# Softmax reciprocals widened by VectorE and turned by two transposes, in place of selector matmuls

**Profiler page.** One profiled execution on the slowest core, in us unless ns is written; L12 is line 12 of the kernel. 1 busy time (PEld: TensorE's weight loads), 2 busy tenths in 40 slices (PEclk: granted clock), 3 DMA queues, 4 the chain that ended last, 5 costly groups with the idle time before them and its releaser, 6 DMA issues.

```text
span 1613.2 us, 35120 instructions
## 1 busy us (share of the span) xinstructions
PE 1539.4 (95%) x11936; PEld 1313.5 (81%) x11936; DVE 1239.3 (77%) x4564; ACT 892.6 (55%) x2948; POOL 212.5 (13%) x286
## 2 busy tenths in 40 slices
PE   2999999999999999869999999999999999999998
PEld 2788888888888888747888888888888888888887
DVE  3799999999999999846777667667766766776664
ACT  2888888888888888823333332333333233333332
POOL 3222222222222222000000000000000000000000
PEclk9899999999999999969999999999999999999999
DMA  1000000000000000000000000000000000000000
GB/s 52 20 24 23 24 23 23 23 23 23 24 23 24 23 24 23 6 8 1 14 14 1 14 14 14 1 14 14 1 14 14 14 1 14 14 14 1 14 14 13
DMA packets 19472, 25.78 MB, mean 16 GB/s; under 512 B 3360, under 2 KB 17088, under 8 KB 19168
## 3 DMA queue, kind: packets, MB, share of 16 engines
q1 hardware_dynamic: 14176, 14.63, 3.0%
q0 software_dynamic: 5120, 8.92, 2.2%
HBM read 15.15 MB, written 8.39 MB: 15 GB/s over the span
## 4 chain that ended last, share of the span: by engine, by line
PE 53%; DVE 3%; ACT 0%; issue 0%; POOL 0%; DVEq 0%; POOLq 0%
PE out_ps L907 16%; PE gate_ps L894 16%; PE up_ps L894 16%; PE combine_ps L888 2%; PE misc_ps L865 1%; PE misc_ps L857 1%; PE misc_ps L880 0%; DVE hid L1096 0%; PE misc_ps L872 0%; DVE hid_lo L1103 0%; ACT hid_hi L1203 0%; DVE beats L1057 0%; DVE rank L1058 0%; DVE ties L1056 0%; DVE stats L961 0%
## 5 line engine op out<-in xcount | busy, mean ns | idle before, releaser
L639 ACT ACTIVATE probs<-probs,neg_max 128x128 f32<-128x128 f32 x1024 | 396.4, 391 | 23.3 <-DVE recip L464 15.2
L1203 ACT ACTIVATE hid_hi<-hid 128x512 fp32r<-128x512 f32 x192 | 121.3, 632 | 316.1 <-DVE hid L1096 316.1
L1198 ACT ACTIVATE silu<-gate_ps 128x512 f32<-128x512 f32 x192 | 115.0, 599 | 251.0 <-PE gate_ps L894 250.8
L894 PE MATMUL up_ps<-xT,ffn_hi 128*128 128x512 f32 x768 | 242.1, 396 | 0.0
L894 PE MATMUL gate_ps<-xT,ffn_hi 128*128 128x512 f32 x768 | 241.8, 396 | 0.0
L456 DVE CUSTOM_DVE_ANT_0 probs<-scores_ps,mask 128x128 f32<-128x128 f32 x1024 | 228.1, 281 | 10.2 <-issue 10.2
L907 PE MATMUL out_ps<-ffn_hi,hid_hi 128*128 128x256 f32 x768 | 220.8, 288 | 1.0 <-DVE hid_lo L1103 1.0
L907 PE MATMUL out_ps<-ffn_lo,hid_hi 128*128 128x256 f32 x768 | 215.0, 280 | 0.0
L907 PE MATMUL out_ps<-ffn_hi,hid_lo 128*128 128x256 f32 x768 | 214.6, 279 | 0.0
L639 ACT ACTIVATION_READ_ACCUMULATOR probs<-probs,neg_max 128x1 f32 x1024 | 194.3, 190 | 0.0
L1103 DVE TENSOR_TENSOR hid_lo<-hid,hid_hi 128x512 fp32r<-128x512 f32 x192 | 132.8, 691 | 60.9 <-ACT hid_hi L1203 50.1
(11 more groups left out here) (126 smaller groups left out, 2647.6 us busy)
## 6 DMA issues: line engine op xcount, KB each, us to landing
out<-h SPq DMA_DIRECT2D x16, 512.0 KB, 2.9
piece<-in_ffn_w SPq DMA_DIRECT2D x32, 144.0 KB, 2.2
probs<-in_attn_w SPq DMA_DIRECT2D x1, 1024.0 KB, 5.5
emb_rows<-in_emb,idx_pair POOLq DMA_INDIRECT x64
a_rows<-in_lora_a,idx_pair POOLq DMA_INDIRECT x64
router_raw<-in_router SPq DMA_DIRECT2D x1, 128.0 KB, 2.1
expert_sel_raw<-in_sel SPq DMA_DIRECT2D x1, 128.0 KB, 2.2
ident<-in_ident SPq DMA_DIRECT2D x1, 64.0 KB, 2.0
```

Of the source, the lines that this page charges most:

```text
L639: last = nc.scalar.activation(probs[:, j, :], probs[:, j, :], ACT.Exp, bias=neg_max[:, j:j + 1], scale=-1.0, accum_out=sums[:, j:j + 1])
L894: mm = nc.tensor.matmul(ps[:], w[a][:, k, c * P:(c + 1) * P], xT[:, parity, b, k, :], start=(k == 0 and n == 0), stop=(k == KC - 1 and n = ...
L1198: nc.scalar.activation(silu[:, p % 2, :], gate_ps[p % 2][:], ACT.Silu).then_inc(silu_done, 1)
L1203: nc.scalar.activation(hid_hi[:, p % 2, :], hid[:, p % 2, :], ACT.Copy).then_inc(hid_hi_done, 1)
```

**Old kernel.**

| | before |
|---|---|
| median of 3 runs | 1614.72 us |
| profiled execution: its time, its span | 1614.9 us, 1613.2 us |
| busy in 400 to 500 us: PE, DVE, ACT | 97.69, 93.51, 89.27 us |
| granted TensorE clock there | 1.00 |
| reciprocal of an a sequence: start, duration; its transpose's start | 414.80, 0.24; 415.20 us |
| copy of the turned reciprocals (`recip_T`, 16x128) | 268 ns |
| four transposes of `xn` in one go | 0.66 us |

**Task.**

```python
h = W[x] + scale * (A[x] @ B)
n = layernorm(h)
q, k, v = (proj(w) for w in (q_heads, k_heads, v_heads))     # (batch, head, position, 16)
scores = einsum('bhqd,bhkd->bhqk', q, k) * scale
attn = softmax(where(causal, -inf, scores), axis=-1)
out = einsum('bhqk,bhkd->bhqd', attn, v)
h = h + out.transpose(0, 2, 1, 3).reshape(B, S, D_MODEL) @ output_proj.T
```

**Patch.** VectorE still inverts the 128x16 sums, and then copies each reciprocal 16 times along the row, into 128x256. TensorE transposes the two halves straight into the place in `attn_ps` where the selector matmuls wrote. The 16-row copy, the selector matmuls, the selector's load and the zeroing of `recip` go. The sums are stored in the order of heads instead of that of slots.

```diff
+def head(j):
+    return 8 * (j // 2 % 2) + 2 * (j // 4) + j % 2
...
-        nc.gpsimd.memset(recip[:], 0.0).then_inc(zeros_set, 1)
...
         def turn_recip(n):          # TensorE
-            pe.wait_ge(recip_done, n + 1)
+            pe.wait_ge(recip_wide_out, n + 1)
             need(pe, added, n)
-            nc.tensor.transpose(attn_ps[:, D:D + P], recip[:], ident[:]).then_inc(recip_turned, 1)
+            for c in range(KC):
+                mm = nc.tensor.transpose(attn_ps[:, D + c * P:D + (c + 1) * P], recip_wide[:, c * P:(c + 1) * P],
+                                         ident[:])
+            mm.then_inc(recip_turned, 1)
 
         def attend(n, s):
 
-            pe.wait_ge(recip_T_out, n + 1)
             pe.wait_ge(turn_even_out, 2 * n + 2)
             pe.wait_ge(turn_odd_out, 2 * n + 2)
-            for c in range(KC):
-                nc.tensor.matmul(attn_ps[:, D + c * P:D + (c + 1) * P], head_sel[:, c, :], recip_T[:],
-                                 start=True, stop=True)
...
         def invert_sums(n):         # VectorE
             dve.wait_ge(exps, 4 * n + 4)
+            nc.vector.reciprocal(recip[:], sums[:]).then_inc(recip_done, 1)
+            dve.wait_ge(recip_done, n + 1)
             need(dve, recip_turned, n)
-            nc.vector.reciprocal(recip[:, 0:HEADS], sums[:]).then_inc(recip_done, 1)
-
-        def turn_recip(n):
-            dve.wait_ge(recip_turned, n + 1)
-            need(dve, attn_done, n)
-            nc.vector.tensor_copy(recip_T[:], attn_ps[0:HEADS, D:D + P]).then_inc(recip_T_out, 1)
+            nc.vector.tensor_copy(recip_wide[:].rearrange("p (h d) -> p h d", d=DK),
+                                  recip[:].unsqueeze(2).to_broadcast([P, HEADS, DK])).then_inc(recip_wide_out, 1)
...
             copy_turned(a, 3)
-            turn_recip(a)
             mask_scores(b, 2, 3)
...
             invert_sums(b)
             copy_turned(b, 3)
-            turn_recip(b)
...
-                                            scale=-1.0, accum_out=sums[:, j:j + 1])
+                                            scale=-1.0, accum_out=sums[:, head(j):head(j) + 1])
```

More of the change, by code:

```diff
@@ L110, in attention_block @@
     parity = sb("parity", [P, 2])
-    head_sel = sb("head_sel", [HEADS, KC, P])
     idx = sb("idx", [P, SEQS], I32)
@@ L135, in attention_block @@
     sums = sb("sums", [P, HEADS])
-    recip = sb("recip", [P, P])
-    recip_T = sb("recip_T", [HEADS, P])
+    recip = sb("recip", [P, HEADS])
+    recip_wide = sb("recip_wide", [P, D])
     recip_rows = sb("recip_rows", [P, KC * P])
@@ L159, in attention_block @@
     q_done, k_done, out_done = sem("q_done"), sem("k_done"), sem("out_done")
-    masked, turn_odd_out, recip_done, recip_T_out = sem("masked"), sem("turn_odd_out"), sem("recip_done"), sem("recip_T_out")
+    masked, turn_odd_out, recip_done, recip_wide_out = (sem("masked"), sem("turn_odd_out"), sem("recip_done"),
+                                                        sem("recip_wide_out"))
     recip_rows_out, attn_normed, attn_hi, attn_lo = sem("recip_rows_out"), sem("attn_normed"), sem("attn_hi"), sem("attn_lo")
@@ L183, in _ @@
         sp.dma_start(parity[:], const_d[:, P:P + 2]).then_inc(const_in, 16)
-        sp.dma_start(head_sel[:], const_d[0:HEADS, P + 2:P + 2 + KC * P].rearrange("h (c m) -> h c m", c=KC)
-                     ).then_inc(const_in, 16)
         sp.dma_start(piece[:], ffn_w_d[:, 0:PIECE]).then_inc(piece_in, 16)
@@ L222, in _ @@
         nc.gpsimd.memset(v_wide[:], 0.0).then_inc(zeros_set, 1)
-        nc.gpsimd.memset(recip[:], 0.0).then_inc(zeros_set, 1)
-        pool.wait_ge(zeros_set, 5)
+        pool.wait_ge(zeros_set, 4)
         pool.wait_ge(idx_in, 16)
@@ L361, in qk_read @@
             pe.wait_ge(k_lo, pair + 1)
-        pe.wait_ge(const_in, 64)
-        pe.wait_ge(zeros_set, 5)
+        pe.wait_ge(const_in, 48)
+        pe.wait_ge(zeros_set, 4)
         turn_a(0)
@@ L567, in _ @@
                                 ALU.subtract).then_inc(w_lo, 1)
-        dve.wait_ge(const_in, 64)
-        dve.wait_ge(zeros_set, 5)
+        dve.wait_ge(const_in, 48)
+        dve.wait_ge(zeros_set, 4)
         dve.wait_ge(w_lo, 1)
@@ L687, in _ @@
                              ACT.Copy).then_inc(w_hi, 1)
-        act.wait_ge(const_in, 64)
-        act.wait_ge(zeros_set, 5)
+        act.wait_ge(const_in, 48)
+        act.wait_ge(zeros_set, 4)
         high_x(0)
```

**Effect.** Change in run time: +1.5%.

The changed kernel takes 1639.38 us (median of 4 runs, 1637.74 to 1640.85), 24.7 us more than before; the ratio, taken over all runs of both kernels, is 1.0149, with a 95% interval of 1.0131 to 1.0167.

What follows compares the result with a forecast made beforehand. The VectorE-TensorE loop was taken to set the pace: 0.35 us copy, 0.04 hand-over and 0.12 transpose, less 0.1 slack, gave 0.4 us per sequence, times 64 25 us. Forecast 1638 us, range 1606 to 1652.

Steps and rivals of the forecast that it cites:

- a loop: Attention half: VectorE to TensorE and back, with the reciprocal as one link, sets the pace although every engine is nearly full.
- the link: From VectorE's reciprocal through TensorE's transposes to what VectorE awaits next: predicted to grow 0.4 us per sequence, 25 us over 64.
- 0.35 us of copy: VectorE's added copy to 128x256, before the transposes can start: about 0.35 us per sequence, expected between 290 and 416 ns.
- 0.04 of hand-over: Hand-over in each sequence's link with the added copy: predicted to add 0.04 us.
- 0.12 of transpose: One added TensorE transpose in each sequence's link: predicted to add about 0.12 us.
- 0.1 of slack: Slack in each sequence's link, subtracted from the added copy, hand-over and transpose: some 0.1 us.
- TensorE's saving: Two selector matmuls removed behind the query projection and LoRA product, 0.71 us per sequence: predicted to turn into waiting.
- The way to be wrong that was named: TensorE's own work limits: 0.59 us less per sequence, up to 38 us; kernel near 1602 us. Chance of over 0.3% faster: 0.18.

**Why the prediction was right.**

The forecast was 1638 us and slower; measured were 1639.38 us, 24.7 us or 1.5% slower.

**The main cause.** The change put a VectorE copy and a second transpose between each sequence's reciprocal and the scores that TensorE computes next. VectorE and TensorE hand work to each other in a loop there, and the scores, or the query projection behind them, are what VectorE waits for. The scores used to start 0.60 us (first sequence of a pair) and 0.58 us (second) after the reciprocal's start; they now start 0.99 and 1.01 us after it. The distances between successive reciprocals grew by 0.40 and 0.44 us, as much as the link did. VectorE's idle time ahead of the masking that follows the second sequence's reciprocal went from 0.31 to 0.91 us, of which 0.27 is the place of the removed copy. With the two transposes moved in TensorE's program behind the scores and the projection, and the copy left where it is, the changed kernel took 1604.39 us: once nothing stands behind the transposes that VectorE waits for, no part of the loss is left. The converse was run too: in the kernel before, a copy that TensorE's transpose must wait for took the time to 1637.27 us, and the same copy with nobody waiting for it to 1616.98 us.

**The link's sum.** The forecast was 0.35 us of copy, 0.04 of hand-over and 0.12 of transpose, less 0.1 of slack: 0.4 us for each of 64 sequences, 25 us. Measured were 0.39 and 0.43 us between the reciprocal's and the scores' start, in the first and the second sequence of a pair. The copy took 0.293 us and began 0.03 us after the reciprocal's end; one transpose moved out of the link took 0.11 us off the scores' start. So the copy was put 0.06 us too long, and the slack, which the forecast took from no row, was 0.04 us in the first sequence and nothing in the second. These two misses cancelled: the mechanism was right, but that the forecast came within 2 us of the measured time is in part luck. From the first reciprocal to the last the time grew by 24.8 us in the profiled executions: 18.2 for the copy and 6.6 for the second transpose, by a run with that one transpose moved out of the link. The median of that run, 1629.91 us, gives the copy 14.2 us, so the split is less sure than the sum.

A copy with both sides in SBUF ran in 293 ns although its source repeats each value 16 times, and one of the same size out of PSUM in 417 ns. The Trainium skill, "VectorE: DVE Perf Modes", section "The perf-mode tier table" (with "Why PSUM operands drop a tier" in it), gives float32 copies two elements a cycle within SBUF and one with an operand in PSUM. The two durations agree with that order; whole instructions differ here by a factor of 1.4.

**TensorE's saving turned into waiting.** The forecast said that the selector matmuls stand just where TensorE next waits. Taking them alone out of the kernel before gave 1613.66 us, a ratio of 0.9995 (0.9984 to 1.0006), while TensorE's busy time fell from 97.69 to 92.60 us of each 100. The way to be wrong that was named, TensorE's own work as the limit, is refuted by this: 0.59 us less per sequence would have been up to 38 us. It takes more than a busy row to make an engine the limit. The removed copy of the 16 turned rows was not taken out by itself. But two kernels have the same link, the added copy and one transpose: the kernel before with TensorE made to wait for the added copy, and the changed kernel with its second transpose moved. The second lacks the 16-row copy and the selector matmuls, and yet the distances between reciprocals are 10.68 and 10.16 us in it against 10.68 and 10.20 us. The Trainium skill, "Perfetto Trace Analysis", section "Identifying the Most-Contended Engine", says that TensorE's busy share does not measure well how near it is to its peak. No run here measures that distance; what they show is that a row 97.69 us of 100 busy gained nothing from less work.

**VectorE's own time was not the cost either.** The added copies are some 19 us of VectorE's work in all, close to the measured loss, and a reader of the busy column could take them for the cause. Put into the kernel before with nobody waiting for them, they cost 2.3 us (1616.98 us). With TensorE made to wait for them, and no other difference, the kernel took 1637.27 us. The wait costs, not the work.

**What remains.** With both transposes moved the kernel is 10.2 us faster than before the change. The distances between its reciprocals are 0.10 and 0.19 us shorter than before the change, and the scores, which no longer wait for a reciprocal at all, start 0.11 and 0.18 us sooner after the reciprocal's start. How much of the gain the removed selectors add was not tried, nor the same move in the kernel before.

**What to carry to other kernels.**

Where engines hand work to each other in a loop, price a change by the link between the last producer and what the consumer waits for next, with the program order of each engine in hand: here the scores, which do not read the reciprocals, started 0.3 us later because a transpose ahead of them in TensorE's program waited for a copy. Work added at such a link cost about its full length in this kernel although its engine had room, and work removed elsewhere was worth nothing on an engine that was 98% busy. Place the consumer as late in its engine's program as its own reader allows, before judging the arithmetic.

**What was not expected.**

TensorE's clock differed at the end of the attention, where both kernels do nearly the same work with long gaps. Windows of the kernel before and then of the one after: bounds, length, busy time of PE, PEld, DVE, ACT and POOL, the granted clock, and the DMA's share and GB/s. The clock is the third number from the end.

```profile
676.00:680.00 4.00, 3.12 (x41) 2.66 (x45) 3.53 (x27) 4.00 (x21) 0.00 (x0) 0.91 0.02 4
680.00:684.00 4.00, 3.79 (x34) 2.92 (x26) 2.70 (x10) 2.01 (x10) 0.00 (x0) 0.66 0.00 0
684.00:688.00 4.00, 1.94 (x10) 1.36 (x10) 1.38 (x4) 2.27 (x11) 0.00 (x0) 0.76 0.00 0
688.00:692.00 4.00, 2.93 (x36) 2.16 (x36) 0.93 (x3) 0.00 (x0) 0.00 (x0) 0.50 0.00 0
```

```profile
700.00:704.00 4.00, 3.09 (x28) 2.53 (x28) 3.10 (x21) 4.00 (x21) 0.00 (x0) 1.00 0.00 0
704.00:708.00 4.00, 3.32 (x54) 2.49 (x53) 3.80 (x25) 3.66 (x19) 0.00 (x0) 1.00 0.02 6
...
712.00:716.00 4.00, 1.82 (x38) 1.59 (x38) 1.81 (x5) 0.00 (x0) 0.00 (x0) 1.00 0.00 0
716.00:720.00 4.00, 0.23 (x2) 0.02 (x1) 1.13 (x4) 0.00 (x0) 2.21 (x5) 0.63 0.26 70
```

Before, TensorE was at half its clock, 1.2 GHz, in the last sequence, after it had fallen within 676 to 688 us; after, it kept 2.4 GHz there, with no larger busy share ahead, and fell behind the last sequence's attention, from 716 us. From the last reciprocal to the first expert matmul the kernel before took 25.9 us (685.8 to 711.7), the one after 22.8 us (710.8 to 733.5); part of that is the work that the last sequence no longer has on its way, since nothing overlaps it there. So some 3 us come back once, against the 24.8 us lost before, and the two profiled spans differ by 22.8 us (1613.2 and 1636.0); the medians differ by 24.7, as the profiled execution of the kernel after was its fastest.

The kernel before with TensorE made to wait for the added copy was at 0.50 there too and took 26.0 us, the changed kernel with one transpose moved was at 1.00 and took 23.0. That is part of why the medians of those two differ by more than their stretches from the first reciprocal to the last. Which way the clock goes need not be the kernel's doing. Each kernel was profiled in one execution, and the mean granted clock differs between executions of the same kernel: of 19 of the kernel before, the five of 1616.2 to 1617.7 us had 0.982, the five of 1611.5 to 1613.2 us 0.987 or 0.988. What decides it was not tried.
